# Ahead of the attention loop: row indices first, a small first key chunk, Q's chunks shared with GpSimd

### Which function is being tuned?

```python
x = x + einsum('bct,bcd->bdt', x, weights[cond])
q, k, v = x @ Wq.T, x @ Wk.T, x @ Wv.T           # 8 heads of q, 4 of k and v, 32 numbers each
q, k = rope(rms(q, q_scale), pos), rope(rms(k, k_scale), pos)      # pos = kv_len + t
blk, off = block_tables[b, pos // 16], pos % 16
k_blocks = k_blocks.at[blk, :, off, :].set(k)    # likewise v_blocks
k_all, v_all = k_blocks[block_tables], v_blocks[block_tables]
scores = where((kpos <= pos) & (kpos > pos - 128), q @ k_all * SCALE, -inf)
x = x + softmax(scores) @ v_all @ Wo.T
```

### What was edited?

The comparisons that find the pages and writers of the eight older slots leave the stretch before the row numbers and go between the key chunks; the angles of the rotation now follow the coverage masks, and Q's tables follow the second key chunk. The keys come in six chunks, the first two of four tiles. The scatters and the reads of base pages are placed between GpSimd's weight blocks, and the fill of `new_rows` is issued before the angles on ScalarE. Keys and values of a page set are read back in one transfer of 2 MB each, all on SyncE's queue, and merged one after the other; the stores go out on the same queue. Q's chunks are taken in the order 0, 5, 1, 6, 2, 7, 3, 4; of chunks 5, 6 and 7 GpSimd does the rotation and VectorE only the sums and reciprocals. In the loop's first stage the minima of the scores come before the transposes of values. The diff, cut to its core:

```diff
-        KEY_CHUNKS = ((0, 8), (8, 16), (16, 24), (24, 28), (28, NT))
+        KEY_CHUNKS = ((0, 4), (4, 8), (8, 16), (16, 24), (24, 28), (28, NT))
         KC = len(KEY_CHUNKS)
-        KEY_STEPS = ((9, 18), (19, 25), (26, 30), (31, None))
+        KEY_STEPS = ((9, 10), (10, 12), (17, 20), (25, 28), (29, 30), (None, None))
 
         QC, QN = 8, NT // 8
-        Q_FIRST = 5
+        Q_ORDER = (0, 5, 1, 6, 2, 7, 3, 4)
+        Q_ON_POOL = (5, 6, 7)
+        Q_AT = [Q_ORDER.index(n) for n in range(QC)]
+        Q_TILES = [QN * n + k for n in Q_ORDER for k in range(QN)]
...
-        LAYS = tuple((kv, j) for kv in range(2) for j in ORDER)
+        LAYS = tuple((kv, j) for j in ORDER for kv in range(2))
...
+        def read_back(j):
+            return MERGE[j].rearrange("p (o c) -> p o c", o=BLOCK), pages[j]
...
+            put_at = {4: (0, 2), 5: (2, 7), 6: (7, 12)}
             for q in range(8):
                 if q % 2 == 0:
                     add_eye(q // 2)
                 w_diag(q)
-                if q == 5:
-                    pool.wait_ge(lhs_set, 1)
-                    pool.wait_ge(kept_w, 4)
-                    pool.wait_ge(tables_k, 4)
-                    pool.wait_ge(tables_q, 4)
+                if q == 2:
+                    pool.wait_ge(base_set, 1)
+                    get_base(1)
+                if q == 3:
                     pool.wait_ge(lhs_tok_set, 1)
-                    get_base(ORDER[0])
-                if q == 6:
-                    get_base(ORDER[1])
-                    get_base(ORDER[2])
-            pool.wait_ge(row_set, 1)
-            pool.wait_ge(rows_filled, 16)
-            for n in range(KC):
-                put_rows(n)
+                    get_base(0)
+                if q == 4:
+                    pool.wait_ge(row_set, 1)
+                    pool.wait_ge(rows_filled, 16)
+                if q in put_at:
+                    put_rows(*put_at[q])
+            put_rows(12, 16)
+            pool.wait_ge(kept_w, 4)
+            pool.wait_ge(tables_k, 4)
+            pool.wait_ge(tables_q, 4)
+            pool.wait_ge(matched, BACK)
+            get_base(2)
+            put_rows(16, NT)
+
+            def rotate_on_pool(n):
+
+                pool.wait_ge(q_squared, Q_AT[n] + 1)
+                for j in range(QN * n, QN * (n + 1)):
+                    k = Q_ON_POOL.index(n) * QN + j - QN * n
+                    q2 = q3[:, j, :].rearrange("p (h d) -> p h d", d=HD)
+                    pa, pb = (a.rearrange("p (h d) -> p h d", d=HD) for a in (PA, PB))
+                    if k:
+                        pool.wait_ge(pool_rotated, k)
+                    pool.tensor_tensor(pa, q2, COS_Q[:, j, :].unsqueeze(1).to_broadcast([P, H, HD]), ALU.mult).then_inc(pool_step, 1)
+                    for half in range(2):
+                        pool.tensor_tensor(pb[:, :, HALF * half:HALF * (half + 1)], q2[:, :, HALF * (1 - half):HALF * (2 - half)],
+                                           SIN_Q[:, j, HALF * half:HALF * (half + 1)].unsqueeze(1).to_broadcast([P, H, HALF]),
+                                           ALU.mult).then_inc(pool_step, 1)
+                    pool.wait_ge(pool_step, 3 * (k + 1))
+                    pool.tensor_tensor(q2, pa, pb, ALU.add).then_inc(pool_rotated, 1)
...
+            rotate_on_pool(Q_ON_POOL[0])
+            pool.wait_ge(q_rstd, Q_AT[0] + 1)
             scale_q(0)
             scale_q(1)
             mask(0)
             mask(1)
+            rotate_on_pool(Q_ON_POOL[1])
             pool.wait_ge(idx_set, 2)
             pool.wait_ge(upd_k_stored[ORDER[0]], 16)
             gather_cache(0, *keys[:3])
-
-            for j in range(WR):
-                pool.wait_ge(upd_k_stored[j], 16)
-            gather_new(0, KG, k_in, upd[0])
             pool.wait_ge(upd_v_stored[ORDER[0]], 16)
             gather_cache(0, *values[:3])
             gather_cache(1, *keys[:3])
             gather_cache(1, *values[:3])
+            rotate_on_pool(Q_ON_POOL[2])
+
+            for j in range(WR):
+                pool.wait_ge(upd_k_stored[j], 16)
+            gather_new(0, KG, k_in, upd[0])
             for j in range(WR):
                 pool.wait_ge(upd_v_stored[j], 16)
             gather_new(0, VG, v_in, upd[1])
             gather_new(1, KG, k_in, upd[0])
             gather_new(1, VG, v_in, upd[1])
+            pool.wait_ge(pool_rotated, QN * len(Q_ON_POOL))
...
-            for s in range(SLOTS):
-                dve.scalar_tensor_tensor(MATCHES[:, NBLK * s:NBLK * (s + 1)], c("column"), slot_no[:, s:s + 1], TBL,
+            for s in range(BACK, SLOTS):
+                dve.scalar_tensor_tensor(MATCHES[:, NBLK * (s - BACK):NBLK * (s - BACK + 1)], c("column"), slot_no[:, s:s + 1], TBL,
                                          ALU.is_equal, ALU.mult, accum_out=blk[:, s:s + 1]).then_inc(dve_step, 1)
-            steps[0] += SLOTS
...
+            def pages_of(a, b):
+
+                for s in range(a, b):
+                    dve.scalar_tensor_tensor(SAME_W[s % 2][:, 0:NBLK], c("column"), slot_no[:, s:s + 1], TBL,
+                                             ALU.is_equal, ALU.mult, accum_out=blk[:, s:s + 1]).then_inc(matched, 1)
+                    dve.wait_ge(matched, s + 1)
+
+            def writers_of(a, b):
+
+                for s in range(a, b):
+                    same = SAME[s % 2]
+                    link(dve.tensor_scalar(same, ROWS, blk[:, s:s + 1], None, ALU.is_equal))
+                    dve.tensor_tensor_reduce(out=SAME_W[s % 2], in0=same, in1=c("writer"), scale=1.0, scalar=0.0,
+                                             op0=ALU.mult, op1=ALU.max, accum_out=match[:, s:s + 1]).then_inc(dve_step, 1)
+                    steps[0] += 1
+
             dve.wait_ge(row_ps, 1)
             dve.tensor_copy(row_idx, PS[6][:, 128:128 + NT]).then_inc(row_set, 1)
-
...
+            dve.wait_ge(tables_k, 4)
+            rope_keys(0)
+            rope_keys(1)
+            for part in table_parts(COS_Q, SIN_Q, 0):
+                dve.tensor_tensor(*part, ALU.mult).then_inc(tables_q, 1)
+            pages_of(0, 5)
+            rope_keys(2)
+            pages_of(5, BACK)
+            writers_of(0, 4)
+            rope_keys(3)
+            rope_keys(4)
+            writers_of(4, 6)
+            rope_keys(5)
+            writers_of(6, BACK)
...
-            for n in range(Q_FIRST):
-                rotate_q(n)
-            for i in range(WR):
+            dve.wait_ge(tables_q, 4)
+            rotate_q(0)
+            only_sum_q(5)
+            dve.wait_ge(idx_ps, 1)
+            dve.tensor_copy(idx_cache, PS[6][:, 0:NG]).then_inc(idx_set, 1)
+            dve.tensor_copy(idx_upd, PS[6][:, NG:2 * NG]).then_inc(idx_set, 1)
+            rotate_q(1)
+            only_sum_q(6)
+            for i in range(2):
                 lay_back(i)
-            rotate_q(Q_FIRST)
-            for i in range(WR, 2 * WR):
+            rotate_q(2)
+            for i in range(2, 4):
                 lay_back(i)
-            for n in range(Q_FIRST + 1, QC):
-                rotate_q(n)
+            only_sum_q(7)
+            for i in range(4, 6):
+                lay_back(i)
+            rotate_q(3)
+            rotate_q(4)
...
+                    if not loop and n == 0:
+                        lowest_of(j, m8)
                     if more:
                         turn(*turn_args, c_)
                     if loop or 2 <= j < NS + 2:
                         invert(j - 2, (m8 - 2) % 8)
-                    if new:
+                    if new and (loop or n > 0):
                         lowest_of(j, m8)
                     if loop or 4 <= j < NS + 4:
                         divide(j - 4, (m8 - 4) % 8)
@@ -780,6 +848,8 @@
             for half in range(2):
                 turn(KG, KT, k_in, kt_set, 0, 0, half)
             for n in range(4):
+                if n == 2:
+                    dve.wait_ge(pool_rotated, QN * len(Q_ON_POOL))
...
+            act.wait_ge(l0_first_in, 16)
+            fill = new_rows.rearrange("(n r) c -> n (r c)", r=BLOCK // 2)
+            act.dma_start(fill, k_blocks.rearrange("n g o d -> n (g o d)")[0:fill.shape[0], :]).then_inc(rows_filled, 16)
...
-                if j == 8:
+                if j == 13:
...
+            count_writers()
             pe.wait_ge(kept_w, 2)
             layer0(0)
             for j in range(NT):
@@ -1005,25 +1069,23 @@
                     layer0(j + 1)
                 if j:
                     project_kv(j - 1)
-                if j == 7:
+                if j == 5:
+                    spread_rows()
...
+            for i, j in enumerate(Q_TILES):
...
+                if i == 7:
+                    spread_pages()
```

More of the change, by code:

```diff
@@ L123, in build @@
         ROWS = sb("rows", NW)[:, :]
-        small = sb("small", 600)
+        small = sb("small", 660)
         ints = sb("ints", 120, I32)
@@ L148, in build @@
         row_of, row_shifted, lost, rep_row, bits = cut(WR * BLOCK), cut(WR * BLOCK), cut(WR * BLOCK), cut(WR), cut(4)
```

(139 more changed lines are left out.)

22 lines of the change are left out of this document (8 added, 14 removed).

### What does the profiler show before the change?

One profiled execution on the slowest core, in us unless ns is written; L12 is line 12 of the kernel. 1 busy time (PEld: TensorE's weight loads), 2 busy tenths in 40 slices (PEclk: granted clock), 3 DMA queues, 4 the chain that ended last, 5 costly groups with the idle time before them and its releaser, 6 DMA issues.

```text
span 432.6 us, 13047 instructions
## 1 busy us (share of the span) xinstructions
PE 342.9 (79%) x5032; PEld 261.8 (61%) x5032; DVE 345.5 (80%) x637; ACT 270.9 (63%) x869; POOL 222.6 (51%) x247
## 2 busy tenths in 40 slices
PE   0399989996041003599999999999999999999996
PEld 0177878875030001377777777777777777777774
DVE  3999976899225992866798999989898998989842
ACT  1357677645010120575788888888888887888882
POOL 1323388777800104544575767667575766756200
PEclk9999999999758555555999999999999999999998
DMA  5999396122599546322234342333334343342101
GB/s 172 270 428 323 114 379 240 50 78 78 156 290 354 185 175 230 124 72 70 78 105 141 101 133 85 114 126 118 118 89 132 100 128 99 104 143 68 48 25 38
DMA packets 39894, 63.61 MB, mean 147 GB/s; under 512 B 12827, under 2 KB 34235, under 8 KB 35424
## 3 DMA queue, kind: packets, MB, share of 16 engines
q0 software_dynamic: 11760, 33.16, 23.7%
q1 hardware_dynamic: 21376, 17.59, 13.0%
q10 hardware_dynamic: 6736, 12.58, 8.9%
HBM read 93.08 MB, written 21.50 MB: 265 GB/s over the span
## 4 chain that ended last, share of the span: by engine, by line
PE 56%; DVE 16%; DMA 10%; POOL 9%; issue 7%; SPq 1%; ACT 1%; POOLq 0%; DVEq 0%
PE bank L1080 16%; PE bank L1046 12%; PE bank L1058 8%; PE bank L1067 8%; PE bank L1090 8%; POOL new_rows L392 7%; DMA arena<-new_rows 5%; PE bank L1038 4%; DVE arena L697 2%; DMA arena<-in_v_blocks,ints 2%; POOL arena L384 1%; DMA arena<-updated_v,ints 1%; DMA consts<-in_consts 1%; DVE arena L594 1%; DVE arena L593 1%
## 5 line engine op out<-in xcount | busy, mean ns | idle before, releaser
L719 DVE STREAM_TRANSPOSE arena<-arena 128x1024 f32<-128x1024 f32 x64 | 120.8, 1890 | 9.5 <-DMA arena<-updated_v,ints 9.5
L896 ACT ACTIVATE arena<-bank,arena 128x176 f32<-128x176 f32 x256 | 99.7, 405 | 17.6 <-DVE arena L727 17.6
L727 DVE TENSOR_REDUCE arena<-bank 128x2 f32<-128x352 f32 x128 | 59.9, 507 | 29.6 <-PE bank L1046 29.6
L1080 PEld LDWEIGHTS bank<-arena 88*64 88x64 f32 x2048 | 67.2, 142 | 14.3 <-issue 10.8
L1080 PE MATMUL bank<-arena 88*64 88x32 f32 x2048 | 74.4, 227 | 0.8 <-DVE arena L742 0.2
L903 ACT ACTIVATE arena<-bank 88x512 f32<-88x512 f32 x128 | 69.0, 589 | 3.1 <-PE bank L1058 3.1
L440 POOL TENSOR_SCALAR arena<-consts,small 128x176 f32<-128x176 f32 x32 | 28.2, 881 | 67.9 <-PE bank L1046 67.8
L909 ACT ACTIVATE arena<-bank 88x512 f32<-88x512 f32 x64 | 38.0, 594 | 39.6 <-PE bank L1067 39.3
L1046 PE MATMUL bank<-arena 32*64 32x176 f32 x1024 | 57.2, 341 | 0.0
L896 ACT ACTIVATION_READ_ACCUMULATOR arena<-bank,arena 128x1 f32 x256 | 52.9, 207 | 0.0
L1067 PE MATMUL bank<-consts,arena 128*88 128x128 f32 x256 | 43.5, 296 | 7.8 <-DVE arena L719 7.7
(11 more groups left out here) (137 smaller groups left out, 530.2 us busy)
## 6 DMA issues: line engine op xcount, KB each, us to landing
x_res<-in_x SPq DMA_DIRECT2D x4, 1024.0 KB, 8.5
out<-arena SPq DMA_DIRECT2D x32, 128.0 KB, 1.7
arena<-new_rows SPq DMA_DIRECT2D x3, 1024.0 KB, 15.4
arena<-new_rows ACTq DMA_DIRECT2D x3, 1024.0 KB, 18.2
updated_k<-arena SPq DMA_DIRECT2D x3, 1024.0 KB, 9.8
updated_v<-arena ACTq DMA_DIRECT2D x3, 1024.0 KB, 6.1
consts<-in_consts SPq DMA_DIRECT2D x1, 885.5 KB, 5.0
l_rows<-q_rows SPq DMA_DIRECT2D x1, 512.0 KB, 3.0
```

Of the source, the lines that this page charges most:

```text
L719: dve.transpose(turned[p][:, cols].rearrange("p (g k o) -> p g o k", g=G // 2, o=BLOCK), buf[p][:, cols].rearrange("p (g o d) -> p g o d", ...
L727: ins = dve.tensor_reduce(NMAX[m][:, 2 * r:2 * r + 2], S_PS[2 * c_ + r][:, 0:2 * KEYS].rearrange("p (y k) -> p y k", k=KEYS), AX.X, ALU.min)
L896: ins = act.activation(PR[c_][:, u, :], S_PS[2 * c_ + r][:, KEYS * y:KEYS * (y + 1)], ACT.Exp, bias=NMAX[m][:, u:u + 1], scale=-1.0, accum ...
L1080: ins = pe.matmul(O_PS[c_][64 * x:64 * (x + 1), 64 * y + HD * r:64 * y + HD * (r + 1)], PT[m % 4][0:CH, at_:at_ + 64], VR[n2][0:CH, from_: ...
```

### What were the times without the change?

| | before |
|---|---|
| median of 3 runs | 434.22 us |
| the profiled execution's own time | 434.47 us |
| span of its trace | 432.6 us |
| busy PE, DVE, ACT, POOL | 342.9, 345.5, 270.9, 222.6 us |
| DMA traffic | 63.61 MB, mean 147 GB/s |
| chain that ended last, by engine | PE 56%, DVE 16%, DMA 10%, POOL 9%, issue 7% |

### What was expected?

One serial chain ahead of the loop (row indices and keys, scatters, read-back, merge, store, gather, first transposes) was taken as the bound; 8 + 12 + about 6 = 26 us off 434.2 gives 408 us, range 395 to 420.

### Faster or slower?

Slower: a run takes 2.3% more time than it did.

The changed kernel took 449.6 us (median of 4 runs, 442.20 to 470.77) against 434.29 us before: a ratio of 1.0234, 95% interval 1.0122 to 1.0346. By this measurement it is slower; a second one, the last of the experiments, puts the loss lower. Executions of one kernel, before and after alike, differ by how long TensorE's clock stays at half in the loop; the ratios leave out the longest ones, and since the trace after is one of these, its times are compared only ahead of the loop.

A forecast was written before the change was run, and what follows sets the result against it.

The forecast's parts named there:

- forecast gain of 26 us: Ahead of the loop: 8 us from scatters, 12 from read-back and merges, about 6 from the tail.
- Then two rotations on VectorE, the stores and gathers in parallel, and first key transposes near 144 us: Between last merge, near 131 us, and loop: first key transposes near 144 us, first minima near 150 in place of 176.
- the sum: Gains ahead of the loop: 8 + 12 + about 6 = 26 us, taking 434.2 us to 408 us.
- The forecast's own way to slower: GpSimd's 48 rotation operations before gathers, 1.2 us each, 58 us; loop at 176 us or later, 436 us; slower 0.05.
- First scatter near 48 us: Start of GpSimd's scatters, at 64.45 us before: page and writer comparisons moved off the row-index path, first key chunk four tiles.
- Scatters done near 103 us: End of GpSimd's scatters: late key projection makes them wait for later chunks; 8 us gained, not 16.
- Read-back and merges 28 us: From last scatter to last merge, near 131 us: 3 contiguous transfers replace 6 strided ones; 12 us gained in the sum.
- The tail, minima ahead of the values' transposes: At the loop's start: minima no longer wait for values; about 6 us gained.

The follow-up runs named there:

- the last of the experiments: The changed kernel measured once more, nothing altered, against the kernel before: ratio 1.0073 (0.9965 to 1.018), runs of 439.69, 439.81 and 442.98 us.

### Why was the prediction wrong?

The forecast was 408 us (395 to 420); the measured time is 449.6 us, on the other side of 434.3. A second measurement gave 441.4 us, a ratio of 1.0073 (0.9965 to 1.018) to the kernel before. In both the forecast gain of 26 us is missing.

**Main cause.** Three of Q's chunks are rotated on GpSimd, one after another, ahead of the gathers of updated pages that GpSimd also has to issue. From the end of the scatters at 110.6 us to the first of these gathers at 171.07 us GpSimd worked for 60.4 us almost without a break: 9.6, 19.5 and 9.8 us for the three rotations, 16.5 for scalings and masks that took 6.0 before, 5.0 for the gathers from the old cache. Before the change, that gather went out at 146.57 us. The loop's first minima came at 181.7 us in place of 176.2, 5.5 us late, and VectorE waited 20.7 us just before. With all chunks rotated on VectorE and everything else of the change kept, the gather went out at 151.4 us, the minima came at 163.2 us and the kernel took 419.1 and 420.5 us, a ratio of 0.9592 (0.9467 to 0.9718). With the rotations left on GpSimd but the second and third put behind the gathers it took 426.4 us. So the rest of the change is worth 3 to 5%, and this part took back all of it.

**The step that failed.** "Then two rotations on VectorE, the stores and gathers in parallel, and first key transposes near 144 us": they came at 176.0 us. VectorE and the read-back were reckoned; GpSimd's own program behind the last scatter was not put into the sum. In the sum's terms: the scatters ended 1.1 us earlier and not 8; read-back and merges took 31.7 us in place of 38.9, 7.2 less and not 12; and from the last merge to the first minima it took 39.4 us in place of 25.5, 13.8 more where 6 less were forecast. Together the first minima came 5.5 us late and not 26 us early. The forecast's own way to slower named the right mechanism, 48 rotation operations of 1.2 us each (58 us) on GpSimd ahead of the gathers, with the loop starting at 176 us or later and 436 us in all, and gave slower a chance of 5%. The three rotations took 38.9 us, 0.81 us an operation with its gaps and not 1.2, but scalings and masks were held up too, 10.5 us more than before, and the gathers from the old cache took 5.0, together 60.4 us; that this comes so near to 58 is luck.

**Held up by VectorE.** Beside the merges two scalings of Q took 5.48 us on GpSimd, against 1.20 us before with VectorE idle. With nothing changed but the mask of the merge, moved from SBUF to PSUM, they took 1.19 us beside merges of nearly the same length (4.74 us for two, against 5.34), and the gather came 12.2 us earlier, 10.5 of them from the scalings and masks. The Trainium skill (SBUF — State Buffer, "Who interferes with whom") says that a VectorE instruction with two SBUF inputs contends with a GpSimd instruction that reads SBUF. The traces agree, 5.48 against 1.19 us. The change itself had moved that mask from PSUM to SBUF, and the prediction passed over it.

**First scatter near 48 us: right** (47.17 us).

**Scatters done near 103 us: 7.6 us too early.** They ended at 110.6 us. The forecast had them wait for later key chunks; from the third scatter on, at 59.10 us, they waited for keys only once, 1.75 us at the third chunk (71.80 us). It was GpSimd's own program that set their end: 30 scatters, the remaining weight work and two base reads took 51.5 us almost without a break. The third scatter was late because a weight block ahead of it waited 7.9 us for TensorE's layer 0. Part of that is the earlier fill of `new_rows`: Wo landed 31.6 us after issue in place of 5.6, and TensorE waited 3.7 us for it in the middle of layer 0 and the key projection. With the fill put back alone the first scatter waited 9.45 us for the fill in turn, the scatters ended 2.5 us earlier, and the kernel was still 1.0% slower than before (1.0048 to 1.0152).

**Read-back and merges 28 us: 31.7 us** (110.6 to 142.3), against 39 before. The direction was right. With all rotations on VectorE the scatters ended at 111.9 us, no earlier than before the change, the last merge at 145.2 us and the first minima came at 163.2 us: of the 13.0 us gained there, about 5.5 come from read-back and merges and 7.5 from the shorter way from the last merge to the minima.

**The tail, minima ahead of the values' transposes: not shown on its own.** The order is as meant, minima at 181.68 us and the next transposes at 182.55, but no run changes it alone. In the changed kernel keys and values were gathered 1.3 us apart (171.07 and 172.41 us), so it was the keys that ended the wait.

**From the first minima on** the loop itself has not changed. In the trace with the fill put back it took 258.1 us from there to the end (180.21 to 438.3), before 256.4 us (176.19 to 432.6). The two shortest executions of the changed kernel span 437.8 and 438.0 us, 5.2 and 5.4 us above the trace before, which is about the delay of the minima. In the trace after the change the time from the first minima to the end was 269.5 us, 13.1 more than before, with the clock at half in the loop for 56 us (182 to 238) in place of 28. The four executions of the first measurement had mean granted clocks of 0.833 to 0.884, these two 0.896: the rest of the 449.6 us goes with the clock. Whether the change makes its long stretch at half more frequent is not shown.

### What carries over to other kernels?

When work is moved to an engine that looks idle, add up that engine's own program from its last busy piece to whatever others wait for next: here 60.4 us stood ahead of one gather of 1.0 us. An engine that issues transfers should issue those whose data is ready before work that nobody waits for yet. Where an operation's inputs lie can decide whom it holds up: here a mask copied from PSUM to SBUF made GpSimd's operations last as long as the merges beside them.

### What did the runs show of the hardware that was not expected?

TensorE's granted clock fell to half (1.2 GHz of 2.4) as the loop began, even when extra matmuls had kept TensorE busy at full clock for 43.44 of the 44 us up to 177 us. Between the last of these and the first matmul of the loop at 179.31 us it idled 2.86 us. The clock then stayed at half from 180 us to 246 us although TensorE was busy for 64.78 of these 66 us. The Trainium skill (TensorE: Matmul & The Clock Gate, Part 1) says that the throttled state is the default and that activity releases it. In this stretch it did not, and what released it later stays open. In the trace before, the clock was at half in the loop for some 28 us (176 to 204.7 us), in the trace after for some 56 us (182 to 238 us). How long it lasts differs between executions of one kernel: of the kernel before, one had a span of 432.4 us at a mean granted clock of 0.898 and another 460.7 us at 0.83.
